# LoRA factors B0 and B1 turned by VectorE block transposes instead of TensorE products with the identity

### Which function is being tuned?

```python
# layer 0: W, b dense; A = lora_As[adapter], Bm = lora_Bs[adapter] (rank 16)
x = x + einsum('bti,oi->bto', x, W) + b + 2.0 * einsum('btr,bro->bto', einsum('bti,bir->btr', x, A), Bm)
# layer 1: W1 dense; Wr router; A1 (8 x 16 x 1024); B1 (8 x 1024 x 16)
logits = einsum('btd,ed->bte', x, Wr) + 5.0 * one_hot(language)
topw, topi = top_k(logits, 2)
gates = sum(one_hot(topi) * softmax(topw))
x = x + einsum('btd,od->bto', x, W1) + 2.0 * einsum('bter,bte,eor->bto', einsum('btd,erd->bter', x, A1), gates, B1)
```

### What does the change do?

B0 and B1 are laid out by their loads so that VectorE's transpose, which turns each block of 32 by 32 in place, gives the wanted order. B0 comes by four loads for each batch row, and B1 by one for each expert, with runs of 16 numbers (64 bytes). VectorE turns each once in SBUF, and ScalarE and VectorE make the high and low parts from the turned tile in SBUF, not from PSUM. The re-ordering copies on ScalarE and the sixteen TensorE transposes are gone. The loads of A0 for the first pair, of B1 and of x change their place in SyncE's order.

```diff
-        def b1_target(w, g):
-            return b1[:, w, :].rearrange("q (p j) -> q j p", j=OT)[:, g * PER_BANK:(g + 1) * PER_BANK, :]
+        def b0t_target(w):
+            return b0t[:, w, :, :].rearrange("p k (b j) -> p b k j", b=4)
...
 @block.sync
             for b in range(BATCH):
                 s = slot_id(b)
-                sp.dma_start(b0_raw[b * R0:(b + 1) * R0, :], lora_b0[bass.ds(s, 1), :, :]...).then_inc(b0_in, 16)
-                if b == 0:
-                    load_a0(s)
+                rows, columns = b % 2 * R0, b // 2 * (D // 4)
+                for a in range(4):
+                    sp.dma_start(b0_raw[32 * a + rows:32 * a + rows + R0, columns:columns + D // 4],
+                                 lora_b0[bass.ds(s, 1), :, D // 4 * a:D // 4 * (a + 1)]...).then_inc(b0_in, 16)
+                if b == BATCH - 1:
+                    load_a0(slot_id(0))
...
-            sp.wait_ge(b0_ordered, 1)
-            sp.dma_start(b1_raw[:, :].rearrange("p (e n) -> p e n", e=E),
-                         lora_b1.rearrange("e (p j) r -> p e (j r)", p=P)).then_inc(b1_in, 16)
-            sp.wait_ge(b1_ordered, 1)
+            sp.wait_ge(b0_turned, 1)
+            for expert in range(E):
+                group, columns = slice(32 * (expert // 2), 32 * (expert // 2) + 32), slice(expert % 2 * R1, (expert % 2 + 1) * R1)
+                sp.dma_start(b1_raw[group, :].rearrange("j (b c) -> j b c", c=32)[:, :, columns],
+                             lora_b1[expert].rearrange("(b j) r -> j b r", j=32)).then_inc(b1_in, 16)
+            sp.wait_ge(b1_turned, 1)
             load_x(0, 0)
             sp.wait_ge(bw_lo_done, len(PIECES))
             for part in range(2):
                 sp.dma_start(bw_scratch[:, part, :], bw[part][:, :]).then_inc(bw_stored, 16)
-            sp.wait_ge(b1_turned, 2)
+            sp.wait_ge(b1_lo_done, 1)
             load_x(0, 1)
...
 @block.tensor
             m_product(1, 1)
-            pe.wait_ge(ident_made, 1)
-            pe.wait_ge(b0_ordered, 1)
             pe.wait_ge(first_copied, KT)
-            turn_ordered(B0T_BANKS, b0_turned)
...
-            pe.wait_ge(b0t_lo_done, 2)
+            pe.wait_ge(b0t_lo_done, 1)
             pe.wait_ge(ar_lo_done, 2)
...
-            pe.wait_ge(b1_ordered, 1)
-            pe.wait_ge(bw_lo_done, 2)
-            turn_ordered(B1_BANKS, b1_turned)
...
-            pe.wait_ge(b1_lo_done, 2)
...
 @block.scalar
-            copy(ordered[...], b0_raw[...]).then_inc(b0_ordered, 1)
             upper_high(0)
+            act.wait_ge(b0_turned, 1)
+            copy(b0t_target(0), by_chunk(b0_blocks[:, :])).then_inc(b0t_hi_done, 1)
             upper_high(1)
-            for g in range(2):
-                act.wait_ge(b0_turned, g + 1)
-                copy(b0t[:, 0, g * PER_BANK:(g + 1) * PER_BANK, :], in_bank(B0T_BANKS[g])).then_inc(b0t_hi_done, 1)
-            act.wait_ge(b1_in, 16)
-            copy(ordered[...], b1_raw[...]).then_inc(b1_ordered, 1)
...
             upper_high(3)
-            for g in range(2):
-                act.wait_ge(b1_turned, g + 1)
-                copy(b1_target(0, g), in_bank(B1_BANKS[g])).then_inc(b1_hi_done, 1)
+            act.wait_ge(b1_turned, 1)
+            copy(b1[:, 0, :], b1_blocks[:, :]).then_inc(b1_hi_done, 1)
...
 @block.vector
             add_bias(0, 4)
+            dve.wait_ge(b0_in, 4 * 16 * BATCH)
+            nc.vector.transpose(b0_blocks[:, :], b0_raw[:, :]).then_inc(b0_turned, 1)
             upper_low(0)
             add_bias(4, 6)
+            dve.wait_ge(b0t_hi_done, 1)
+            low_of(b0t_target(1), by_chunk(b0_blocks[:, :]), b0t_target(0), b0t_lo_done)
             upper_low(1)
-            for g in range(2):
-                dve.wait_ge(b0t_hi_done, g + 1)
-                ks = slice(g * PER_BANK, (g + 1) * PER_BANK)
-                low_of(b0t[:, 1, ks, :], in_bank(B0T_BANKS[g]), b0t[:, 0, ks, :], b0t_lo_done)
...
+            dve.wait_ge(b1_in, 16 * E)
+            dve.wait_ge(b0t_lo_done, 1)
+            nc.vector.transpose(b1_blocks[:, :], b1_raw[:, :]).then_inc(b1_turned, 1)
             upper_low(3)
-            for g in range(2):
-                dve.wait_ge(b1_hi_done, g + 1)
-                low_of(b1_target(1, g), in_bank(B1_BANKS[g]), b1_target(0, g), b1_lo_done)
+            dve.wait_ge(b1_hi_done, 1)
+            low_of(b1[:, 1, :], b1_blocks[:, :], b1[:, 0, :], b1_lo_done)
```

More of the change, by code:

```diff
@@ L118, in build @@
         wide_raw, wide_turned = at("wide_raw", "b1", [P, D // 2 * 3]), at("wide_turned", "s2", [P, D // 2 * 3])
-        b0_raw, ordered = at("b0_raw", "s0", [P, D]), at("ordered", "s1", [P, D])
-        b1_raw = at("b1_raw", "s0", [P, D])
+        b0_raw, b0_blocks = at("b0_raw", "s0", [P, D]), at("b0_blocks", "s1", [P, D])
+        b1_raw, b1_blocks = at("b1_raw", "s0", [P, D]), at("b1_blocks", "s1", [P, D])
         z = at("z", "s2", [P, WIDE])
@@ L165, in build @@
             sem("b0t_hi_done"), sem("bw_hi_done"), sem("bias_hi_done"), sem("b1_hi_done"))
-        b0_ordered, b1_ordered = sem("b0_ordered"), sem("b1_ordered")
         x_hi_done, s_hi_done, h_part_done, hT_done, exp_done, g_hi_done = (
@@ L255, in build @@
         M_BANKS = [(0, 2), (1, 3), (6, 7), (4, 5), (3, 2), (6, 7), (1, 4), (0, 5)]
-        B0T_BANKS, BW_BANKS, B1_BANKS, Z_BANKS = (4, 5), (0, 2, 1), (0, 2), (7, 4, 5)
+        BW_BANKS, Z_BANKS = (0, 2, 1), (7, 4, 5)
         BANK_A, BANK_B, BANK_C, BANK_D, BANK_E, BANK_AR, BANK_T = 3, 0, 2, 1, 5, 6, 4
@@ L264, in x_part @@
             return w.rearrange("p k n -> p (k n)")[:, t * D:(t + 1) * D].rearrange("p (k n) -> p k n", k=KT)
-        def b1_target(w, g):
-            return b1[:, w, :].rearrange("q (p j) -> q j p", j=OT)[:, g * PER_BANK:(g + 1) * PER_BANK, :]
-        def in_bank(b):
-            return ps[:, b, :].rearrange("p (k n) -> p k n", k=PER_BANK)
+        def b0t_target(w):
+            return b0t[:, w, :, :].rearrange("p k (b j) -> p b k j", b=4)
         WIDTHS = (F, G, HA)
@@ L402, in _ @@
                 s = slot_id(b)
-                sp.dma_start(b0_raw[b * R0:(b + 1) * R0, :], lora_b0[bass.ds(s, 1), :, :].rearrange("s r o -> (s r) o")
-                             ).then_inc(b0_in, 16)
-                if b == 0:
-                    load_a0(s)
+                rows, columns = b % 2 * R0, b // 2 * (D // 4)
+                for a in range(4):
+                    sp.dma_start(b0_raw[32 * a + rows:32 * a + rows + R0, columns:columns + D // 4],
+                                 lora_b0[bass.ds(s, 1), :, D // 4 * a:D // 4 * (a + 1)].rearrange("s r o -> (s r) o")
+                                 ).then_inc(b0_in, 16)
+                if b == BATCH - 1:
+                    load_a0(slot_id(0))
             sp.dma_start(languages[:, :], language_ids.rearrange("(a b) -> a b", a=1).to_broadcast([P, BATCH])
                          ).then_inc(languages_in, 16)
-            sp.wait_ge(b0_ordered, 1)
-            sp.dma_start(b1_raw[:, :].rearrange("p (e n) -> p e n", e=E),
-                         lora_b1.rearrange("e (p j) r -> p e (j r)", p=P)).then_inc(b1_in, 16)
-            sp.wait_ge(b1_ordered, 1)
+            sp.wait_ge(b0_turned, 1)
[4 more added lines that the diff above has]
+            sp.wait_ge(b1_turned, 1)
             load_x(0, 0)
@@ L508, in m_product @@
                 product(lambda k: w0_part(m, k), M_BANKS[m][which], (w1g, w1h)[which]).then_inc(m_summed, 1)
-            def turn_ordered(banks, done):
-                for g in range(2):
[L512 to L515, removed]
             def begin_ar(n, t, first_pair=False):
@@ L658, in pair @@
                 if first_pair:
-                    pe.wait_ge(b1_lo_done, 2)
+                    pe.wait_ge(b1_lo_done, 1)
                 add_lora1(0, BANK_C, N2)
@@ L868, in _ @@
                 first_out(m)
[L869 to L872, removed]
             upper_high(0)
+            act.wait_ge(b0_turned, 1)
+            copy(b0t_target(0), by_chunk(b0_blocks[:, :])).then_inc(b0t_hi_done, 1)
             upper_high(1)
-            for g in range(2):
-                act.wait_ge(b0_turned, g + 1)
-                copy(b0t[:, 0, g * PER_BANK:(g + 1) * PER_BANK, :], in_bank(B0T_BANKS[g])).then_inc(b0t_hi_done, 1)
-            act.wait_ge(b1_in, 16)
-            copy(ordered[:, :].rearrange("p (j e r) -> p e j r", j=OT, e=E),
-                 b1_raw[:, :].rearrange("p (e j r) -> p e j r", e=E, j=OT)).then_inc(b1_ordered, 1)
             upper_high(2)
```

### What did one profiled run look like?

How to read it: one execution, slowest core, us unless ns; L and a number is a source line. 1 busy time by engine, 2 the same in 40 slices (tenths; PEclk the granted TensorE clock), 3 DMA queues, 4 the chain that set the end, 5 groups by cost and what they waited for, 6 DMA issues and landing times.

```text
span 354.3 us, 5415 instructions
## 1 busy us (share of the span) xinstructions
PE 341.4 (96%) x1774; PEld 305.7 (86%) x1774; DVE 234.4 (66%) x513; ACT 108.3 (31%) x209; POOL 49.3 (14%) x44
## 2 busy tenths in 40 slices
PE   0999999999999999999999999999999999999996
PEld 0999999999999998888888888888888888888884
DVE  2777997999549898894763664664656557466313
ACT  2534462421350665141141241241232123123100
POOL 3000000000040000150320330240050040032000
PEclk9999999999999999999999999999999999999999
DMA  8999922010510000518017017107206305404003
GB/s 197 212 228 214 179 55 60 25 36 0 194 35 2 1 0 4 123 34 241 7 55 221 2 25 238 14 8 230 40 0 211 67 0 179 99 0 152 0 0 118
DMA packets 34519, 31.05 MB, mean 88 GB/s; under 512 B 12198, under 2 KB 28618, under 8 KB 34506
## 3 DMA queue, kind: packets, MB, share of 16 engines
q1 hardware_dynamic: 33130, 30.23, 33.7%
q10 hardware_dynamic: 1376, 0.66, 0.9%
HBM read 21.29 MB, written 9.58 MB: 87 GB/s over the span
## 4 chain that ended last, share of the span: by engine, by line
PE 90%; DVE 6%; DMA 1%; ACT 1%; issue 0%; POOL 0%; ACTq 0%; DVEq 0%; POOLq 0%
PE ps L491 23%; PE ps L493 23%; PE ps L492 23%; PE ps L565 6%; PE ps L527 6%; PE ps L532 2%; PE ps L560 2%; PE ps L673 2%; DVE slots L1004 2%; DVE w0m L1004 1%; DMA wide_raw<-in_L_cond_W 1%; DVE t L1070 1%; PE ps L582 1%; PE ps L719 1%; DVE wide_turned L970 1%; PE ps L514 0%
## 5 line engine op out<-in xcount | busy, mean ns | idle before, releaser
L527 PE MATMUL ps<-ar_m,x_hi 128*128 128x304 f32 x128 | 33.2, 338 | 0.0
L472 POOL TENSOR_TENSOR x_lo<-x_turned_even,x_hi 128x1024 fp32r<-128x1024 f32 x8 | 19.6, 2448 | 82.6 <-ACT x_hi L738 82.6
L532 PE MATMUL ps<-ar_m,x_lo 128*128 128x152 f32 x128 | 28.0, 239 | 0.0
L1158 DVE COPY ar_sum<-ps 128x272 f32<-128x272 f32 x8 | 3.5, 442 | 36.7 <-PE ps L590 36.7
L738 ACT ACTIVATE outs<-ps 128x512 f32<-128x512 f32 x24 | 14.3, 596 | 41.1 <-PE ps L493 33.3
L463 POOL TENSOR_TENSOR ar_m<-a_raw,ones 128x128 fp32r<-128x128 f32 x8 | 3.2, 402 | 161.1 <-DMA a_raw<-in_L_cond_lora_As 161.1
L491 PE MATMUL ps<-w0m,x_hi 128*128 128x512 f32 x64 | 25.4, 398 | 0.0
L493 PE MATMUL ps<-w0m,x_lo 128*128 128x512 f32 x64 | 25.1, 392 | 0.0
L492 PE MATMUL ps<-w0m,x_hi 128*128 128x512 f32 x64 | 25.1, 392 | 0.0
L532 PEld LDWEIGHTS ps<-ar_m,x_lo 128*128 128x128 f32 x128 | 23.7, 191 | 0.3
L527 PEld LDWEIGHTS ps<-ar_m,x_hi 128*128 128x128 f32 x128 | 23.5, 189 | 0.4
(11 more groups left out here) (190 smaller groups left out, 898.8 us busy)
## 6 DMA issues: line engine op xcount, KB each, us to landing
out_y<-outs SPq DMA_DIRECT2D x32, 256.0 KB, 2.2
raw<-in_L_cond_W SPq DMA_DIRECT2D x48, 128.0 KB, 8.0
x_even<-in_x SPq DMA_DIRECT2D x32, 128.0 KB, 2.8
x_odd<-in_x SPq DMA_DIRECT2D x32, 128.0 KB, 3.2
b0w<-bw_scratch SPq DMA_DIRECT2D x32, 72.5 KB, 2.3
wide_raw<-in_L_cond_W SPq DMA_DIRECT2D x6, 192.0 KB, 6.2
bw_scratch<-bw_hi SPq DMA_DIRECT2D x1, 580.0 KB, 4.1
bw_scratch<-bw_lo SPq DMA_DIRECT2D x1, 580.0 KB, 6.4
```

The lines of the kernel that those rows point to most:

```text
L472: nc.gpsimd.tensor_tensor(out=x_part(x_lo, t).rearrange("p k (b j) -> p b k j", b=4), in0=by_chunk(x_turned_blocks[t][:, :]), in1=x_part(x ...
L527: return nc.tensor.matmul(bank[:, 0:A_LO.stop], hi[:, k, :], ar_m[:, k, :], start=(k == 0), stop=(k == KT - 1))
L532: nc.tensor.matmul(bank[:, AR_HI.start:A_HI.stop], lo[:, k, :], ar_m[:, k, AR_HI.start:A_HI.stop], start=False, stop=False)
```

### How fast was the old version?

| What | Value |
|---|---|
| Median of the timed runs | 355.42 us |
| Profiled execution: its own time, its span | 356.3 us, 354.3 us |
| TensorE busy | 341.4 us, 96% |
| VectorE busy | 234.4 us, 66% |
| ScalarE busy | 108.3 us, 31% |
| Granted TensorE clock | 1.0 throughout |
| TensorE's waits | 9.4 us for the first weights, 0.2 us for h_stack |
| A TensorE transpose of 128x128 (line 514), 16 in all | 0.273 us each |
| The ScalarE re-ordering of 128x1024, 2 in all | 1.06 us each |
| A VectorE transpose of 128x1024 (line 1095) | 1.25 us |
| B0's loads, 8 of 64 KB, issue to landing | 2.3 us |
| B1's load, one of 512 KB, issue to landing | 3.9 us |

### What happened to the run time?

New time over old: 1.0144, so slower.

| | Before | After |
|---|---|---|
| Median of the timed runs | 355.37 us (6 runs) | 360.76 us (6 runs, 359.61 to 362.59) |
| Ratio to before | | 1.0144, 95% interval 1.0125 to 1.0163 |
| Profiled execution: its time, its span | 356.3, 354.3 us | 361.45, 359.6 us |
| TensorE products and transposes | 1774 | 1758 |
| ScalarE busy | 108.3 us | 104.5 us |

The changed kernel is slower by 1.4%, 5.4 us. The sixteen TensorE transposes are gone, and so is ScalarE's re-ordering.

A forecast was written before the change was run, and what follows sets the result against it. TensorE, busy 96% of the span, was taken to bound the kernel, with VectorE nearly as full. B0's slow issue delays VectorE's chain to h_stack, so 4 us show, less what was sized too high: 358.6 us, range 354.2 to 361.8.

The forecast's parts named there:

- B0 complete near 63 us: SyncE's queue: eight slots of four B0 loads take some 20 us to issue from 40.3 us, plus 2.3 us to land.
- A stall of 2.8 us before `bw`: TensorE asks for B0's parts at about 70.5 us, but VectorE's transpose and following work end near 73.3 us.
- TensorE alone 1.0 us late: After the 2.8 us stall, with sixteen transposes (1.7 us) removed, TensorE by itself would end 1.0 us late.
- The T chain at 121.5 us in place of 117.31: VectorE's chain ending in h_stack begins near 121.5 us, not 117.31; 4 us show, less what was sized too high.
- x was to be turned near 105.5 us instead of 99.5: VectorE comes some 5.7 us late to z, bw stores go out after 97 us, so x is turned later.
- B1's pieces of 64 bytes in 15 to 30 us: B1's loads: 8192 pieces of 64 bytes take 15 to 30 us from 64 us, still landing before 96.
- The other side: Faster issue lands B0 before 58 us, VectorE hardly waits, and TensorE's 1.7 us are kept: 353.7 us.

### Why was the prediction right, and where its sum was off?

The main cause of the 5.4 us is the time that SyncE needs to issue B0's loads. The kernel before issued 8 of them, the changed one 32, and these took from 40.6 to 61.6 us. With half of them issued by GpSimd's queue the kernel took 357.17 us in place of 360.76, so this is worth 3.6 us. The second cause is SyncE's order behind B0: the first x tiles are loaded behind B1's transpose and low part, and `bw` is stored behind the first x tile. With this order alone undone the kernel took 359.40 us, 1.4 us less, of which a part can be the clock. With both undone it took 354.31 us, less than the 355.49 us that the kernel before took beside it. So B0's issue is worth 3.6 us while the order stands, and 5.1 us (359.40 to 354.31) once it is undone.

- **Direction and range.** 358.6 us was forecast, 354.2 to 361.8, with 0.65 for slower. 360.76 us lies inside. The path named was the path taken: SyncE's issue, VectorE waiting before B0's transpose, TensorE waiting before `bw`, and VectorE's late chain of T and S sums (the T chain), whose last link h_stack TensorE's transposes of h wait for.
- **B0 complete near 63 us.** VectorE began its transpose at 62.93 us, after 6.08 us of waiting. The sum, 0.47 us a load and 0.6 us more for a slot's index, gave 20 us of issue, and 21.0 were measured. The Trainium skill, "DMA: Bandwidth & Descriptors", section "Issuing engines are not separate DMA queues", says that issuing from several engines saves only the sequencer's time, "which is usually small relative to the DMA itself". Here that time was the larger one: the loads were issued one after another for 21 us, each landed 1.7 us after its issue, and halving SyncE's share saved 3.6 us.
- **A stall of 2.8 us before `bw`, the product of the B0 rows with the second layer.** 2.81 us measured. VectorE's transpose and the work behind it ended near 73.3 us, as summed.
- **TensorE alone 1.0 us late,** the stall less what the removed transposes give back. The step that was missed: after 2.81 us without work the granted clock was 0.50 for 5.8 us (products of 384 columns 0.32 us apart, not 0.177), 2.6 us more, and TensorE came 3.7 us late to the fifth upper block. The Trainium skill, "TensorE: Matmul & The Clock Gate", section "What's actually happening", gives the two levels as 1.2 and 2.4 GHz. By it the trace agrees: 512 columns took 0.43 us at the low level and 0.23 at the high one. This miss cost about 0.7 us of the sum. With 16 products put into the wait, the clock stayed up there and VectorE's T chain began 0.7 us earlier, at 121.92 us; the kernel took 360.64 us, no different beyond noise, since VectorE was later than TensorE still.
- **The T chain at 121.5 us in place of 117.31, "so 4 us show, less what I sized too high".** This is the term that was mis-sized. The chain began at 122.62 us, 5.3 us late, and all 5.3 showed. A cut from 4.2 to 3.2 us for possible errors had no row behind it, and was the wrong way. The other 1.1 us were missing in the chain itself. x was to be turned near 105.5 us instead of 99.5. The first tile was, at 104.91 us, after 2.02 us of waiting for the stores of `bw`. The second, turned at 100.65 us before, came only at 107.88 us, after 1.73 us of waiting, since its loads were issued at 102.35 us, after B1's low part. That low part was itself late, because VectorE had idled 1.07 us for TensorE's fourth upper block, which the lower clock had delayed.
- **B1's pieces of 64 bytes in 15 to 30 us.** Too long by far, and no row stood behind the estimate: eight loads were issued in 5.6 us, each landing in a median of 2.9 us. With B1's part alone changed the kernel took 355.71 us, no different from before. Since VectorE turned B1 at 95.67 us, the error did not touch the sum.
- **The other side: 353.7 us if B0 came early.** With B0 early, VectorE did not wait, but the kernel took 357.17 us. The 1.7 us of TensorE were there (it was ready 1.85 us sooner) and were lost again, because VectorE's h_stack came no earlier: a gain on TensorE alone became a wait. Behind that wait of 1.98 us the clock fell, which cost 1.6 us more in the profiled run. Nine products put into the wait kept the clock up in all runs, and gave 356.33 us. Only when VectorE's chain moved forward too did the time come near the forecast, at 354.31 us.

What stays open: 0.6 us between the kernel before (355.77 us) and the one with B0 by two queues and the clock held up (356.33 us). In the latter VectorE still waits 1.93 us for the stores of `bw` and 1.93 us for the second x tile, and with B0 by two queues and that order undone the kernel took 354.31 us at mean clocks of 0.998 to 1.0. So the order can hold these 0.6 us, but no run shows it: the one trace there has its transposes of h at 138.66 us, against 139.28 before. Open too is when the clock falls. The two kernels whose profiled execution had the lower clock behind h_stack had been idle 1.97 and 1.98 us, the changed kernel 1.83 us without a fall. Executions of the changed kernel had mean clocks from 0.989 (362.59 us) to 0.999 (359.61 us), so one profile does not tell what each of them met.

### What carries over to other kernels?

Count the load instructions that a layout needs, and the registers that they read, along with the bytes: here 0.5 us an instruction plus 0.6 us an index, in one queue, set the time, while neither bytes nor 64-byte pieces did. Where two engines are level, work taken off one only becomes its waiting, until the other's chain moves too; find the point where they meet (here the transposes of h) and measure every variant by when it is reached. And a wait of 2 to 3 us on TensorE may be followed by a lower clock: here, behind waits of 1.97 to 2.97 us, it took another 1.5 to 2.6 us of TensorE's time. Independent products put into the wait show how much of the loss that is.

### What did the runs show of the hardware that was not expected?

- 2.81 us without work on TensorE were followed by 5.8 us at a granted clock of 0.50, and 1.98 us without work, later in the kernel, by products of 512 columns 0.43 us apart for about 3.4 us. In another execution 1.83 us were followed by full speed. And 2.97 us without work, at the same place as the 2.81, were followed by only 3.3 us at 0.51, which began 1 us after the work did: the longer wait had the shorter low stretch.
- 8192 pieces of 64 bytes, in eight loads, were no burden: 5.6 us of issue and 2.9 us to land, beside 3.9 us for the one load of B1 in pieces of 512 bytes before.
- GpSimd's queue issued 16 loads in 35.9 to 46.6 us (first start to last), beside 16 on SyncE in 40.2 to 50.1, with index reads in both: the two rates are nearly alike. But a load then took 4.3 us to land from GpSimd's issue and 2.9 from SyncE's (medians), against 1.7 with SyncE alone.
